# Deferred softmax normalization, and staging copies on VectorE, in a macaron transformer layer

**Profile.** One profiled execution on the slowest core, in us unless ns is written; L12 is line 12 of the kernel. 1 busy time (PEld: TensorE's weight loads), 2 busy tenths in 40 slices (PEclk: granted clock), 3 DMA queues, 4 the chain that ended last, 5 costly groups with the idle time before them and its releaser, 6 DMA issues.

```text
span 5658.1 us, 51401 instructions; the slowest of 8 cores (5618.4 to 5658.1 us)
## 1 busy us (share of the span) xinstructions
PE 4127.3 (73%) x16625; PEld 1615.1 (29%) x16625; DVE 2376.8 (42%) x3719; ACT 1128.1 (20%) x2166; POOL 828.2 (15%) x637
## 2 busy tenths in 40 slices
PE   1259999999998235356666666663269999999997
PEld 0123444444443011111111111111123444444443
DVE  2233655556555123232222322223243665556554
ACT  1110111111110200026255252551110111111110
POOL 1221222222221000000000000001221322222221
PEclk9999999999999567677777777765579999999999
DMA  2033123331330178731120220110033213332232
GB/s 69 19 71 60 44 54 63 65 72 37 56 67 16 35 69 51 47 67 30 23 38 15 40 35 15 29 17 10 17 71 60 55 43 67 67 67 51 47 67 67
DMA packets 387907, 268.17 MB, mean 47 GB/s; under 512 B 221557, under 2 KB 344629, under 8 KB 387648
## 3 DMA queue, kind: packets, MB, share of 16 engines
q1 hardware_dynamic: 305072, 147.35, 13.7%
q0 software_dynamic: 82576, 117.53, 13.6%
HBM read 352.95 MB, written 29.43 MB: 68 GB/s over the span
## 4 chain that ended last, share of the span: by engine, by line
PE 68%; DVE 13%; DMA 6%; issue 5%; ACT 4%; POOL 2%; SPq 1%; DVEq 0%; ACTq 0%; POOLq 0%
PE pm2f L488 16%; PE pt1ef L428 14%; PE pt1of L435 14%; PE ppv L897 5%; DVE rz L923 4%; PE psc L879 3%; PE pz L927 2%; POOL htmf L284 2%; DMA v_d<-vsb 2%; PE pqe L879 1%; PE pm2f L494 1%; PE pgbf L414 1%; PE ptrf L294 1%; ACT hsf L299 1%; PE pqe L797 1%
## 5 line engine op out<-in xcount | busy, mean ns | idle before, releaser
L428 PE MATMUL pt1ef<-hbf,arena 128*128 128x512 bf16 x4096 | 971.0, 380 | 74.2 <-DMA arena<-w1oT 74.2
L488 PE MATMUL pm2f<-arena,acgf 128*128 128x512 bf16 x4096 | 934.2, 389 | 80.6 <-POOL acgf L469 65.5
L435 PE MATMUL pt1of<-hbf,arena 128*128 128x512 bf16 x4096 | 967.6, 379 | 0.0
L469 POOL TENSOR_TENSOR acgf<-pqf,gbcf 128x512 bf16<-128x512 f32 x512 | 650.6, 1271 | 1719.9 <-DVE pqf L463 1719.9
L499 DVE TENSOR_TENSOR x_sb<-pm2f,x_sb 128x512 f32<-128x512 f32 x512 | 354.3, 692 | 704.1 <-PE pm2f L488 549.1
L453 ACT ACTIVATE slf<-v0f 128x512 f32<-128x512 f32 x512 | 322.6, 630 | 1315.8 <-DVE v0f L444 1315.6
L488 PEld LDWEIGHTS pm2f<-arena,acgf 128*128 128x128 bf16 x4096 | 401.8, 100 | 629.9 <-issue 187.4
L428 PEld LDWEIGHTS pt1ef<-hbf,arena 128*128 128x128 bf16 x4096 | 396.2, 98 | 594.4 <-issue 127.7
L435 PEld LDWEIGHTS pt1of<-hbf,arena 128*128 128x128 bf16 x4096 | 400.9, 98 | 483.4 <-issue 0.4
L448 DVE TENSOR_SCALAR l1f<-pt1of,b1o_sb 128x512 f32<-128x512 f32 x512 | 384.6, 751 | 310.6 <-PE pt1of L435 310.6
L923 DVE RECIPROCAL rz<-ppv 1x512 f32<-1x512 f32 x64 | 214.5, 3352 | 637.3 <-PE ppv L897 636.3
(11 more groups left out here) (158 smaller groups left out, 2269.1 us busy)
## 6 DMA issues: line engine op xcount, KB each, us to landing
hbf<-h_d SPq DMA_DIRECT2D x64, 1024.0 KB, 5.7
arena<-w1eT POOLq DMA_DIRECT2D x16, 2048.0 KB, 21.9
arena<-w1oT POOLq DMA_DIRECT2D x16, 2048.0 KB, 15.9
arena<-w2T POOLq DMA_DIRECT2D x32, 1024.0 KB, 11.5
vbq<-v_d SPq DMA_DIRECT2D x32, 520.0 KB, 7.3
arena<-kro_d SPq DMA_DIRECT2D x32, 512.0 KB, 3.5
x_sb<-x SPq DMA_DIRECT2D x1, 8192.0 KB
h_d<-hsf SPq DMA_DIRECT2D x32, 256.0 KB, 2.3
```

Source lines behind the costliest of these rows:

```text
L428: ins = T.matmul(p_t1e[bk][:, :], w1e_b[:, dc * D + ic * 128: dc * D + (ic + 1) * 128], hbuf[hb][:, dc * 512:(dc + 1) * 512], start=(dc == ...
L435: ins = T.matmul(p_t1o[bk][:, :], w1o_b[:, dc * D + ic * 128: dc * D + (ic + 1) * 128], hbuf[hb][:, dc * 512:(dc + 1) * 512], start=(dc == ...
L469: PL.inc(G.tensor_tensor(acgv[:, ic, tt * 512:(tt + 1) * 512], pp[bk][:, :], gbc[:, :], ALU.mult))
L488: ins = T.matmul(pm[:, :], acgv[:, ic, tc * 128:(tc + 1) * 128], w2_b[wb][:, ic * 512:(ic + 1) * 512], start=(ic == 0), stop=(ic == NDC - ...
```

**Timings so far.**

- time, median of 2 runs: 5689.14 us (5651.44 and 5726.84)
- the profiled execution's own time: 5659.12 us
- span of its slowest core: 5658.1 us
- TensorE matmul busy: 4127.3 us (73%)
- VectorE busy: 2376.8 us (42%)
- ScalarE busy: 1128.1 us (20%)
- reciprocals, line 923: 64 of 3352 ns
- broadcast of 1/Z, line 927: 113.8 us busy, 64 calls in two passes each
- granted TensorE clock, mean of the core: 0.858 of full
- granted clock, 2480 to 3860 us (attention pairs, with the query projections): 0.74

**Reference program.**

```python
# x: (8, 2048, 1024); 16 heads of 64; 8 experts, 2 chosen per token
x = x + 0.5 * ffn(layernorm(x))      # rms norm, gate, swiglu experts, + its input
x = x + attn(layernorm(x))
x = x + 0.5 * ffn(layernorm(x))

def attn(x):
    Q = rope(x @ wq.T); K = rope(x @ wk.T); V = x @ wv.T
    scores = Q @ K^T / sqrt(64)               # per head, 2048 x 2048
    weights = softmax(scores)
    return (weights @ V) @ wo_w.T + wo_b

def ffn(x):                                   # every expert, weighted by its gate
    h = rmsnorm(x); logits = h @ gate_w.T + gate_b
    wts, idx = softmax over the top 2 logits
    return x + sum_k wts_k * mlp2(swiglu(mlp1(h)))[idx_k]
```

**Patch.**

- The normalizer of a pair is no longer emitted at the end of the pair, but after the first four score blocks and exponentials of the next pair; the last pair of a query tile is normalized at once. The wait for the freed accumulator moves from the first score to the first value matmul.
- 1/Z is written as bf16, and the ones that spread it are bf16.
- In the three staging loops VectorE copies the transposed blocks in place of ScalarE, each transpose waits for the copy out of its own PSUM buffer, and the SBUF tile that collects the copies has two buffers.
- `ones_sb` shrinks from 512 to 128 elements.

```diff
--- before.py
+++ after.py
@@ -134,7 +134,7 @@
         b1o_sb = stk.enter_context(nc.sbuf_tensor("b1o_sb", [128, 64], F32))
         gb_sb = stk.enter_context(nc.sbuf_tensor("gb_sb", [1, NE], F32))
         wob_sb = stk.enter_context(nc.sbuf_tensor("wob_sb", [1, D], F32))
-        ones_sb = stk.enter_context(nc.sbuf_tensor("ones_sb", [1, 512], F32))
+        ones_sb = stk.enter_context(nc.sbuf_tensor("ones_sb", [1, 128], F32))
         oAB_sb = stk.enter_context(nc.sbuf_tensor("oAB_sb", [128, 128], BF16))
         idf_sb = stk.enter_context(nc.sbuf_tensor("idf_sb", [128, 128], F32))
         idb_sb = stk.enter_context(nc.sbuf_tensor("idb_sb", [128, 128], BF16))
@@ -162,10 +162,12 @@
                             b1o3.rearrange("i p e -> p i e")))
         LD.dma(Sy.dma_start(gb_sb[:, :], gbr))
         LD.dma(Sy.dma_start(wob_sb[:, :], wob))
-        LD.dma(Sy.dma_start(ones_sb[:, :], onesr))
+        LD.dma(Sy.dma_start(ones_sb[:, :], onesr[0:1, 0:128]))
         LD.dma(Sy.dma_start(idf_sb[:, :], idf))
         LD.dma(Sy.dma_start(oh_sb[:, :].rearrange("p (e c) -> p e c", e=NE),
                             ohdiv.rearrange("e p c -> p e c")))
+        ones_bf = stk.enter_context(nc.sbuf_tensor("ones_bf", [1, 64], BF16))
+        WGC.dma(G.dma_start(ones_bf[:, :], onesr[0:1, 0:64]))
         WGC.dma(G.dma_start(oAB_sb[:, :], onesAB))
         WGC.dma(G.dma_start(idb_sb[:, :], idf))
         WGC.dma(G.dma_start(gwT_sb[:, :].rearrange("p (dc e) -> p dc e", e=NE),
@@ -259,7 +261,8 @@
                 u_sb = ph.enter_context(nc.sbuf_tensor(f"u{tag}", [128, D], F32))
                 h1_sb = ph.enter_context(nc.sbuf_tensor(f"h1{tag}", [128, D], F32))
                 htm = ph.enter_context(nc.sbuf_tensor(f"htm{tag}", [128, D], BF16))
-                hstage = ph.enter_context(nc.sbuf_tensor(f"hs{tag}", [128, NDC * 128], BF16))
+                hstage = [ph.enter_context(nc.sbuf_tensor(f"hs{tag}{i}", [128, NDC * 128], BF16))
+                          for i in range(2)]
                 lg_sb = ph.enter_context(nc.sbuf_tensor(f"lg{tag}", [128, 8], F32))
                 top8 = ph.enter_context(nc.sbuf_tensor(f"top{tag}", [128, 8], F32))
                 gtmp = ph.enter_context(nc.sbuf_tensor(f"gq{tag}", [128, 24], F32))
@@ -270,9 +273,11 @@
                 p_gt = ph.enter_context(nc.psum_tensor(f"pgt{tag}", [8, 128], F32))
 
                 W.wait(Sc, AC)
-                sc_hd = 0
-                pe_gate = 0
+                sc_hd = [0, 0]
+                pe_gate = [0, 0]
+                dv_tr = [0, 0]
                 for tc in range(NTC):
+                    hs = hstage[tc % 2]
                     W.wait(V, AC)
                     DV.inc(V.tensor_scalar(u_sb[:, :], xv[:, tc, :], mt[:, tc:tc + 1],
                                            at[:, tc:tc + 1], ALU.subtract, ALU.mult))
@@ -290,26 +295,28 @@
                     for dc in range(NDC):
                         pt = p_tr[dc % 2]
                         if dc >= 2:
-                            W.wait(T, AC)
+                            W.wait(T, DV, dv_tr[dc % 2])
                         PE.inc(T.transpose(pt[:, :], htm[:, dc * 128:(dc + 1) * 128],
                                            idb_sb[:, :]))
-                        W.wait(Sc, PE)
-                        W.wait(Sc, SHD, sc_hd)
-                        W.wait(Sc, PE, pe_gate)
-                        AC.inc(Sc.copy(hstage[:, dc * 128:(dc + 1) * 128], pt[:, :]))
-                    ac_h = AC.n
-                    W.wait(Sy, AC, ac_h)
-                    sc_hd = sdma(SHD, Sy,
-                                 h_d[:, :, tc * 128:(tc + 1) * 128].rearrange("dc p f -> p dc f"),
-                                 hstage[:, :].rearrange("p (dc f) -> p dc f", f=128))
-                    W.wait(T, AC, ac_h)
+                        W.wait(V, PE)
+                        W.wait(V, SHD, sc_hd[tc % 2])
+                        W.wait(V, PE, pe_gate[tc % 2])
+                        DV.inc(V.tensor_copy(hs[:, dc * 128:(dc + 1) * 128], pt[:, :]))
+                        dv_tr[dc % 2] = DV.n
+                    dv_h = DV.n
+                    W.wait(Sy, DV, dv_h)
+                    sc_hd[tc % 2] = sdma(
+                        SHD, Sy,
+                        h_d[:, :, tc * 128:(tc + 1) * 128].rearrange("dc p f -> p dc f"),
+                        hs[:, :].rearrange("p (dc f) -> p dc f", f=128))
+                    W.wait(T, DV, dv_h)
                     for dc in range(NDC):
-                        T.matmul(p_lg[:, :], hstage[:, dc * 128:(dc + 1) * 128],
+                        T.matmul(p_lg[:, :], hs[:, dc * 128:(dc + 1) * 128],
                                  gwT_sb[:, dc * NE:(dc + 1) * NE],
                                  start=(dc == 0), stop=False)
                     PE.inc(T.matmul(p_lg[:, :], ones_sb[0:1, 0:128], gb_sb[0:1, :],
                                     start=False, stop=True))
-                    pe_gate = PE.n
+                    pe_gate[tc % 2] = PE.n
                     W.wait(Sc, PE)
                     AC.inc(Sc.copy(lg_sb[:, :], p_lg[:, :]))
                     W.wait(V, AC)
@@ -508,12 +515,15 @@
                 phase_barrier()
                 mt, at, _ = stats_norm("attn", "a0", ph)
                 utm = ph.enter_context(nc.sbuf_tensor("utm", [128, D], BF16))
-                astage = ph.enter_context(nc.sbuf_tensor("astage", [128, NDC * 128], BF16))
+                astage = [ph.enter_context(nc.sbuf_tensor(f"astage{i}", [128, NDC * 128], BF16))
+                          for i in range(2)]
                 p_tr = [ph.enter_context(nc.psum_tensor(f"patr{i}", [128, 128], BF16))
                         for i in range(2)]
                 W.wait(Sc, AC)
-                sc_ad = 0
+                sc_ad = [0, 0]
+                dv_tr = [0, 0]
                 for tc in range(NTC):
+                    ast = astage[tc % 2]
                     W.wait(V, AC)
                     DV.inc(V.tensor_scalar(utm[:, :], xv[:, tc, :], mt[:, tc:tc + 1],
                                            at[:, tc:tc + 1], ALU.subtract, ALU.mult))
@@ -522,16 +532,18 @@
                     for dc in range(NDC):
                         pt = p_tr[dc % 2]
                         if dc >= 2:
-                            W.wait(T, AC)
+                            W.wait(T, DV, dv_tr[dc % 2])
                         PE.inc(T.transpose(pt[:, :], utm[:, dc * 128:(dc + 1) * 128],
                                            idb_sb[:, :]))
-                        W.wait(Sc, PE)
-                        W.wait(Sc, SAD, sc_ad)
-                        AC.inc(Sc.copy(astage[:, dc * 128:(dc + 1) * 128], pt[:, :]))
-                    W.wait(Sy, AC)
-                    sc_ad = sdma(SAD, Sy,
-                                 attin_d[:, :, tc * 128:(tc + 1) * 128].rearrange("dc p f -> p dc f"),
-                                 astage[:, :].rearrange("p (dc f) -> p dc f", f=128))
+                        W.wait(V, PE)
+                        W.wait(V, SAD, sc_ad[tc % 2])
+                        DV.inc(V.tensor_copy(ast[:, dc * 128:(dc + 1) * 128], pt[:, :]))
+                        dv_tr[dc % 2] = DV.n
+                    W.wait(Sy, DV)
+                    sc_ad[tc % 2] = sdma(
+                        SAD, Sy,
+                        attin_d[:, :, tc * 128:(tc + 1) * 128].rearrange("dc p f -> p dc f"),
+                        ast[:, :].rearrange("p (dc f) -> p dc f", f=128))
 
             load_w3(SATW, wqe_b, wkeT, guard=(PE, PE.n))
             load_w3(SATW, wqo_b, wkoT)
@@ -714,7 +726,7 @@
                 vbuf = [ph.enter_context(nc.sbuf_tensor(f"vbq{i}", [128, 2 * 16 * 65], BF16))
                         for i in range(2)]
                 Ebuf = Ebuf_v
-                rz = [ph.enter_context(nc.sbuf_tensor(f"rz{i}", [1, 512], F32))
+                rz = [ph.enter_context(nc.sbuf_tensor(f"rz{i}", [1, 512], BF16))
                       for i in range(2)]
                 zb = [ph.enter_context(nc.sbuf_tensor(f"zb{i}", [64, 512], F32))
                       for i in range(2)]
@@ -855,6 +867,37 @@
                     W.wait(T, DV)
                     prev_exp = {}
                     sc_banks = [p_sc[0], p_sc[1], p_qe, p_qo]
+                    pending = [None]
+
+                    def emit_normalize():
+                        if pending[0] is None:
+                            return
+                        cN, pvm = pending[0]
+                        pending[0] = None
+                        for hh in range(2):
+                            pvb = p_pv[hh]
+                            W.wait(V, PE, pvm[(hh, 15)])
+                            W.wait(V, AC, ac_zb.get(hh, 0))
+                            with nc.allow_low_precision(
+                                    reason="softmax normalizer 1/Z to bf16 — same "
+                                           "class as the bf16 attention operands"):
```

(46 more changed lines are left out.)

**Estimate beforehand.** Chains hopping between engines, not any engine's rate, were taken to bound attention and staging. Attention's 151 us (140 + 11) and staging's about 120 us make 270 us off the profiled 5659: 5380 us, between 5300 and 5480.

**Outcome.** Run time went down by 5.4%.

The kernel became faster: the ratio of after to before is 0.9464, with a 95% interval of 0.9451 to 0.9476. The profiled execution took 5342.51 us (span 5341.4 us) against 5659.12 us.

What follows compares the result with a forecast made beforehand.

Steps and rivals of the forecast that it cites:

- the staging: Staging loops: transposes waiting only for their own buffer save about 2.5 us per token tile, about 120 us in all.
- the tile ends: Attention, last pair of each of four query tiles: saves only two broadcasts, 2.7 us each, 11 us in all.
- the attention staging: Attention staging loop, 16 tiles: assumed to gain at the FFN stagings' pace, about 2.5 us a tile; no store wait seen.
- The pairs: Attention, between head pairs: first value matmul 11.3 us after first reciprocal, not 16.27; 5.0 us less in 28 pairs, 140 us.
- The rival idea: Attention: deferred normalizer still ahead of value matmuls in TensorE's queue hides nothing, broadcast carries all; about 5510 us, no chance given.
- The reciprocal did keep its price: Attention normalizer: the reciprocal itself was expected to stay at 3.36 us in each round.
- The clock rival: Attention streams: TensorE's clock stays low, costing up to 230 us, VectorE copies save nothing; about 5740 us, slower 0.02.

**Why the prediction was right, and where its terms were off.**

The forecast was 5380 us, 270 us off 5659 by two terms, 151 us in attention and 120 us in the staging. The change took 5342.51 us in the profiled execution, 317 us less, and the ratio of 0.9464 (0.9451 to 0.9476) is a gain, as forecast. Both mechanisms were right. The two terms that were off by much, at the tile ends and in the attention staging, were both too small; no large errors cancelled.

**The main cause.** Two chains of waits between engines became shorter. One leads from a head pair's sums over the normalizer (1/Z, its broadcast, copy and product) to the next pair's values: the stretch from the first pair to the last became 163 us shorter, 135 of them between the pairs of a tile and 28 between the tiles. The staging loops, in which a transpose no longer waits for the newest copy, became 134 us shorter. With the attention part taken back and only the staging change left, the kernel took 5498.69 us: 160 us below before, and 156 us above the changed kernel.

**The pairs: right in mechanism and size.** The argument was that a broadcast in bf16 shortens each of two rounds to about 5.6 us and that the next pair's scores and exponentials vanish under them, so that values start about 11.3 us after the first reciprocal instead of 16.27. A round took 5.64 us. The first head's value matmul starts 10.31 us after the first reciprocal and the second head's, which waits for the last product and which the chain goes through, 11.50 us after. The distance of two pairs fell from 33.50 to 28.69 us, 4.8 us against 5.0 forecast; over 28 pairs 135 us against 140. On that chain, with the f32 broadcast alone put back the way to the value matmul was 2.37 us longer and the kernel took 5446.85 us; with the deferral alone undone it was 1.87 us longer; with both undone 4.76. The rival idea, that a normalizer which stays ahead of the values in TensorE's queue hides nothing, fell: with the deferral alone undone the kernel took 5407.73 us, 65 more than the changed kernel.

**The reciprocal did keep its price**, as assumed: 3352 ns for 512 elements in one partition, 6.5 ns an element, with f32 and with bf16 output; the product of the same 512 columns takes 683 ns. The Trainium skill, VectorE: DVE Perf Modes, section "First, the fixed hardware budget", says that the reciprocal is an iterative divide with a repeat count of 8. The trace agrees in kind: the cost per element is far above that of a product and does not follow the output type.

**The tile ends: undersized.** The last pair of each of four query tiles was priced at 2.7 us, the two broadcasts alone, so 11 us in all. The three crossings (from the last pair's reciprocal of a tile to the first pair's of the next, with the output projection, the matmuls with `wo`, in between) became shorter by 10.2, 9.3 and 9.0 us, and the stretch behind the last pair by 8.0: 36 us. What fell short is that the prediction gave the matmuls behind the normalizer no gain from the clock. The rest goes with TensorE's clock. The windows of the first crossing, of before and then of after (length, busy us of PE, PEld, DVE, ACT and POOL, granted clock, DMA share, GB/s):

```profile
2737.50:2861.60 124.10, 80.51 (x223) 23.90 (x223) 40.15 (x58) 20.26 (x35) 1.48 (x2) 0.72 0.19 34
```

```profile
2599.40:2713.30 113.90, 70.33 (x221) 22.04 (x221) 40.14 (x57) 20.26 (x35) 1.48 (x2) 0.79 0.21 37
```

TensorE is busy for 10 us less at a granted clock of 0.79 instead of 0.72, and only two passes of the broadcasts, some 2.7 us in all, are work that was removed. The other two crossings went from 0.73 and 0.75 to 0.80 both. The chains of waits behind the last normalizer show where, first of the kernel before, then of after:

```profile
3823.45 3.57 PE pwo L951 x8
3827.02 2.00 PE pwo L955 x2
3829.02 3.53 PE psc L951 x8
3832.55 2.00 PE psc L955 x2
3834.55 3.53 PE pwo L951 x8
```

```profile
3553.46 3.54 PE pwo L977 x8
3557.01 1.05 PE pwo L981 x2
3558.05 1.83 PE psc L977 x8
```

Eight matmuls of the output projection take 3.53 us at the low level (1.2 GHz) and 1.83 us at the high one (2.4 GHz). Before, the low level lasted for five groups, some 14.6 us; after, for one, 3.5 us. The stretch ahead, in which TensorE runs the broadcasts and little else, was 14.17 us before (first reciprocal 3809.28 to first projection 3823.45) and 11.27 us after; these 2.9 us and 5.1 us behind them make the 8.0. In the kernels with the bf16 broadcast the crossings of the slowest cores took 113 to 118.5 us, in those with f32 119 to 124; over all cores the two groups meet, at 113 to 119 and 116 to 124. The length of the idle stretch alone does not decide: with only the staging changed, so with the f32 broadcast and again 14.17 us, the last projection returned to the high level after 3.3 us. That the time of the crossings went with the granted clock is shown; why the clock came back earlier is not.

**The clock rival fell.** The strongest way to a slower kernel was a TensorE clock that stays low in the streams, for up to 230 us. The windows from the first to the last pair's reciprocal (busy us of PE, PEld, DVE, ACT and POOL, granted clock, DMA share, GB/s), of before and then of after, show the opposite:

```profile
2503.10:3809.30 1306.20, 888.97 (x2573) 226.03 (x2573) 346.39 (x284) 624.35 (x1057) 2.97 (x4) 0.74 0.17 28
```

```profile
2399.10:3542.20 1143.10, 770.82 (x2511) 208.68 (x2511) 346.39 (x284) 625.49 (x1057) 2.98 (x4) 0.79 0.19 32
```

The granted clock rose from 0.74 to 0.79 of full. The Trainium skill, TensorE: Matmul & The Clock Gate, Part 1, gives the gate two states, 1.2 and 2.4 GHz, and names a third, 13/16, beside them for a limit on peak current. The trace agrees: the clock records of these two windows hold only 0.5 and 1.0, so a mean of 0.79 is a mix of both, and 0.81 stands in records of the changed kernel only earlier, on two of its cores between 2081 and 2240 us.

**The staging: the wait, as argued, and not the engine.** The prediction blamed each transpose's wait for the newest copy. With VectorE kept and only that wait put back, the kernel lost 1.8% and the copies were 0.74 us apart again; with ScalarE copying and the new wait kept, it stayed at a ratio of 0.9461, and two copies started every 0.77 us. So moving the copies to VectorE, the most visible part of the edit, is worth 7 us in the three loops and nothing that the ratio shows. The FFN tiles gained 2.37 us each against 2.5 forecast. (Eight blocks at 0.37 us less would be 3.0; the first two of a tile were copied as a pair already, and six make 2.2.)

**The attention staging: undersized.** The prediction took this loop to gain as the FFN's staging does and saw no store wait: 2.5 us in 16 tiles, 40 us. It gained 3.63 us a tile, 58 us. The step that failed is that assumption: without a gate computation behind each tile, the copies did wait for the store. The timeline of before, attention staging, shows it:

```profile
1890.46 0.43 ACT L530 COPY astage<-patr 128x128 bf16<-128x128 bf16 x2 [2.53 <-DMA attin_d<-astage]
```

ScalarE sat idle for 2.53 us until the store of the tile before had landed. With one buffer in place of two in the changed kernel, a tile took 5.30 us instead of 3.94, so 22 of the 58 us are the second buffer's; with two buffers and the old wait it took 6.14 us, so 35 are the wait's.

**Not forecast at all** were 10 us between the attention staging and the first pair, with unchanged instructions; there the waits for the store of V fell from 97.7 to 81.2 us. Over the eight cores that stretch took 505 to 531 us before and 502 to 521 us after, so the change is not shown to be their cause.

**What to carry to other kernels.**

When two buffers do not overlap, look at what the refill waits for: a wait for "the newest" of another engine's work makes two buffers behave like one, and a wait for the buffer's own last reader was nearly all of the cure in the FFN staging here, whichever engine copied. A serial tail between two pipelined streams can be covered by the fill of the next stream even if one in-order engine still waits in it, as long as the fill is issued ahead of that wait: here that took 2 us off each of 28 pairs. Before pricing one loop by another that looks the same, check what follows each iteration: a store that is hidden in one may be the longest wait of the other.

**What the runs showed of the hardware that was not expected.**

After a stretch of 11 to 14 us in which TensorE ran only the broadcasts, its granted clock came back to the high level after 3.3 to 14.6 us of dense projection matmuls, with the same instructions: 14.6 us before, 3.5 us with the change, 8.9 us with the f32 broadcast alone put back, 3.3 us with only the staging change. At the crossings between query tiles the granted clock rose from 0.72 to 0.75 of full before to 0.79 to 0.80, and they became 9.0 to 10.2 us shorter, where the instructions that were removed had been priced at 2.7.

A 128x128 bf16 copy out of PSUM takes 265 ns on ScalarE and 224 ns on VectorE, but blocks handled one at a time came 0.77 and 0.74 us apart: two thirds of such a step are the transpose and the handoffs between the engines.

Eight cores that run the same program in one execution differ by up to 26 us in one stretch (K, V and the first queries: 505 to 531 us before). A gain of 10 us there, read on the slowest core alone, shows nothing.
